# Maxima over the partitions in a cross-attention and soft-tree kernel: from GpSimd reductions to matmuls with a repeated weight column

## The chip, the cores and the metric

The kernel runs on one core of one Trainium2 chip. The metric is the device time of one execution in microseconds (us). A core has TensorE (PE, matmuls), VectorE (DVE), ScalarE (ACT), GpSimd (POOL) and SyncE (SP, which issues transfers); each runs its own instructions in order, and they wait for each other on semaphores.

## The reference

One layer of cross-attention and one soft decision tree on `x` of shape (2, 2048, 512), all in float32:

```
x = x + cross_attention(layernorm(x), ctx)      # ctx: (2, 77, 512), 16 heads of 32
x = x + soft_tree(layernorm(x))

cross_attention: Q = xn @ W_Q + b_Q; K, V from ctx; softmax(Q K^T / sqrt(32)) V @ W_O + b_O
soft_tree:       gate = sigmoid((xn @ Wq^T) @ routers^T)          # 255 inner nodes, depth 8
                 leaf_prob = product of gates along each path      # 256 leaves
                 out = (leaf_prob @ leaf_values) @ Wout^T + Wout_b
```

## The kernel before

The 4096 rows are 32 tiles of 128 rows (`NT = 32`, `TPB = 16` of them in each batch entry). All of `x` stays on chip. Float32 matmuls are avoided in the tiles: each operand is written as a high and a low float16 half, and three of the four products are summed (`PASSES`). For that a weight matrix is first scaled by its largest absolute value, so that it fits float16.

That largest value is needed for six operands: `W_Q` (with `b_Q`), K, V, `W_O`, the folded gates `Wq^T routers^T` (`G_`), and the folded leaf values (`LV_`). `absmax` on DVE (L618) takes the maximum along each partition's row into one column of `am`. `all_max` on POOL (L1139) makes from it the maximum over the 128 partitions and writes it into a column of `ar`, on every partition: ten instructions, since four of the operands have two parts. `scale_of` on DVE (L612 to L614) joins two parts, and forms the scale `sc` and its inverse `ar`. ACT then writes the scaled high halves (`high_half`, L955), and DVE or POOL the low halves.

The work is three stretches. The **start** (profile time 0 to about 88) loads weights, projects K (L327) and V (L334), folds the gates (L345) and brings the first tiles into the pipeline. The **attention part** (to about 440) runs `body(i)` for tile i in four groups `g` of four heads: scores (L356), softmax, transposed probabilities (L369), their product with V (L381), and in between, for other tiles, the transposes of the normalised rows (L394), the Q projection (`q_chunks`, L405), the transposes of the context (L418) and the output projection (L430). Iterations -2 to 1, 16, 17 and 30 up are written out, the others are hardware loops. The **tree part** runs `body_b(j)` for pairs of tiles: transposes (`b_x_T`, L536), logits (L552), tanh and the product along the tree, transposes of the leaf probabilities (L566) and their product with the leaf values (`b_mix`, L580).

The order of instructions on each engine is written out by hand in `body` and `body_b`. POOL's list for tile i holds the low halves of the context (L1183), `rstd` of tile i+2 (L1162, L1164), the low halves of Q of tile i+1 (`q_low`, L1170), on which the scores of tile i+1 wait, and those of the normalised rows (L1174). The reductions stand between these: two before everything, K and V at i = -2, the output weights at i = 0, the gates at i = 16, the leaf values at j = 1. PSUM has eight banks: scores in 0 and 1, transposed probabilities in 2 and 3, the product with V in 4 and 5, all transposes in 6 (`tr_bank`), the Q and output projections in 7.

Of the kernel before, what the change touches and what calls it, by code (L numbers as in the profile page):

```python
# [22 lines left out]
ALU = mybir.AluOpType  # L23
ACT = mybir.ActivationFunctionType
AX_X = mybir.AxisListType.X
RMAX = bass.bass_isa.ReduceOp.max

P = 128
B, L, S, D = 2, 2048, 77, 512
H, DK = 16, 32  # L30
KC = D // P
# [21 lines left out]
def build(nc, x, ctxT, W_Q, b_Q, W_K, b_K, W_V, b_V, W_O, b_O, Wq, routersT, leafvT, WoutT, Wout_b,  # L53
          eye, eye16, ones_cols, out):
    ctx = ExitStack()
    with ctx:
# [3 lines left out]
        def sem(name):  # L60
            return ctx.enter_context(nc.semaphore(name))
# [93 lines left out]
        absmax_done, allmax_done, scale_step = sem("absmax_done"), sem("allmax_done"), sem("scale_step")  # L155
# [39 lines left out]
        def chunked(w):  # L195
            return w.rearrange("(c p) n -> p c n", p=P)
# [60 lines left out]
        def _(sp):  # L257
            sp.dma_start(cT[:], chunked(ctxT)).then_inc(cT_in, 16)
            for m in range(KC):
                ms = slice(m * P, (m + 1) * P)  # L260
                sp.dma_start(wk_f[:, :, ms], chunked(W_K)[:, :, ms]).then_inc(wk_in[m], 16)
# [5 lines left out]
            sp.dma_start(ident16[:], eye16).then_inc(consts_set, 16)  # L267
            sp.dma_start(ident[:], eye).then_inc(consts_set, 16)
# [52 lines left out]
        def _(pe):  # L321

            pe.wait_ge(cT_in, 16)
# [6 lines left out]

            pe.wait_ge(wv_in, 16)
# [5 lines left out]
            pe.wait_ge(consts_set, 32)  # L337
# [97 lines left out]
            def body(i, par, b, b_before):  # L435
                if isinstance(i, int) and i == 0:
                    gates([0])
# [19 lines left out]
                for g in range(NG):  # L457
# [28 lines left out]
                    if g == 1 and has(i, 1):  # L486
                        if isinstance(i, int) and i == -1:
                            pe.wait_ge(lo_set[WQ_], KC)
                        q_chunks(i + 1, [0, 1])
                    if g == 2:  # L490
                        if has(i, 1):
                            q_chunks(i + 1, [2])
                        if has(i, -1):
                            ctx_T(i - 1, 0)
                        if has(i, 1):
                            q_chunks(i + 1, [3])
                        if has(i, -1):
                            ctx_T(i - 1, 1)
# [58 lines left out]
            def b_leaf_T(p):  # L557
                if isinstance(p, int) and p == 0:
                    pe.wait_ge(cxT_ready, NT)
                wait(pe, lpl_done, p + 1)  # L560
                wait(pe, lT_ready, p)
                for t in range(2):
                    for a in range(2):
                        for c in range(LC):
                            at = ((t * 2 + a) * LC + c) * P
                            mm = nc.tensor.transpose(tr_bank[:, at:at + P], lph[:, t, a, c * P:(c + 1) * P], ident16[:])  # L566
                mm.then_inc(lT_mm, 1)
# [16 lines left out]
            def body_b(j, par, q):  # L584
                if isinstance(j, int) and j == 0:
                    return
                if has_b(j, -2):
                    b_leaf_T(j - 2)
                if has_b(j, 0):
                    b_logits(j, par)  # L590
                if has_b(j, 1):
                    b_x_T(j + 1)
                if has_b(j, -2):
                    b_mix(j - 2)
# [5 lines left out]
        def _(dve):  # L600
# [8 lines left out]
            def scale_of(c, *, also=None):  # L609

                if also is not None:
                    step(nc.vector.tensor_tensor(ar[:, c:c + 1], ar[:, c:c + 1], ar[:, also:also + 1], ALU.max))  # L612
                step(nc.vector.tensor_scalar(ar[:, c:c + 1], ar[:, c:c + 1], 1e-30, 1.0 / TARGET, ALU.max, ALU.mult))
                nc.vector.reciprocal(sc[:, c:c + 1], ar[:, c:c + 1]).then_inc(scale_set[c], 1)  # L614
                dve.wait_ge(scale_set[c], 1)
# [16 lines left out]
            dve.wait_ge(allmax_done, 2)  # L632
            scale_of(WQ_, also=6)
# [13 lines left out]
            def keys_scale():  # L647
                dve.wait_ge(allmax_done, 3)
                scale_of(K_)

                nc.vector.scalar_tensor_tensor(dq[:, DQ_EXP:DQ_EXP + 1], ar[:, WQ_:WQ_ + 1], DK ** -0.5,
                                               ar[:, K_:K_ + 1], ALU.mult, ALU.mult)
# [19 lines left out]
            def values_scale():  # L672
                dve.wait_ge(allmax_done, 4)
                scale_of(V_)
# [10 lines left out]
            def output_weights_scale():  # L685
                dve.wait_ge(allmax_done, 6)
                scale_of(WO_, also=7)
                nc.vector.scalar_tensor_tensor(dq[:, DQ_OUT:DQ_OUT + 1], ar[:, V_:V_ + 1], 1.0,
                                               ar[:, WO_:WO_ + 1], ALU.mult, ALU.mult)
# [5 lines left out]
            def gates_scale():  # L695
                dve.wait_ge(allmax_done, 8)
                scale_of(G_, also=7)
                nc.vector.tensor_scalar(dq[:, DQ_TANH:DQ_TANH + 1], ar[:, G_:G_ + 1], 0.5, None, ALU.mult)
# [86 lines left out]
            def body(i, par, b, b_before):  # L785
                if isinstance(i, int) and i == -2:
                    query_weights_low([0, 1])
                for g in range(NG):
# [10 lines left out]
                    if isinstance(i, int) and i == 0 and g == 2:  # L799
                        output_weights_scale()  # L800
# [37 lines left out]
                    if isinstance(i, int) and i == TPB + 1:  # L838
                        if g == 0:
                            gates_scale()  # L840
                        else:
                            gates_low(g - 1)
                            if g == 3:
                                gates_low(3)
# [19 lines left out]
            def leaf_values_split():  # L864
                dve.wait_ge(allmax_done, 10)
                scale_of(LV_, also=7)
# [81 lines left out]
        def _(act):  # L948
# [69 lines left out]
            def body(i, par, b, b_before):  # L1018
                for g in range(NG):
# [29 lines left out]
                    if isinstance(i, int) and i == TPB + 1:  # L1049
                        high_half(G_, g_s[:, 0, g, 0:NI], gf[:, g, :]).then_inc(hi_set[G_], 1)  # L1050
# [78 lines left out]
        def _(pool):  # L1129
# [7 lines left out]
            def all_max(col, count):  # L1137
                pool.wait_ge(absmax_done, count)
                nc.gpsimd.partition_all_reduce(ar[:, col:col + 1], am[:, col:col + 1], P, RMAX).then_inc(allmax_done, 1)  # L1139

            all_max(WQ_, 1)
            all_max(6, 2)

# [41 lines left out]
            def body(i, par, b, b_before):  # L1185
# [6 lines left out]
                if isinstance(i, int) and i == 0:  # L1192
                    all_max(WO_, 5)
                    all_max(7, 6)
                if has(i, 2):
                    rstd_of(i + 2)
                if isinstance(i, int) and i == TPB:
                    all_max(G_, 7)
                    all_max(7, 8)
# [14 lines left out]
                if isinstance(i, int) and i == -2:  # L1214
                    all_max(K_, 3)
                    columns_of_ones()
                    all_max(V_, 4)
# [25 lines left out]
            def body_b(j, par, q):  # L1243
                if has_b(j, 2):
                    b_rstd_of(j + 2)
                if isinstance(j, int) and j == 1:
                    all_max(LV_, 9)
                    all_max(7, 10)
                if has_b(j, 2):
                    b_x_low(j + 2)  # L1250
# [31 lines left out]
```

## Time and profile before

Median of three runs: 577.27 us (575.13 to 578.05).

| | |
|---|---|
| profiled execution, its own time | 577.78 us |
| its span, first to last instruction | 576.0 us |
| mean granted TensorE clock | 0.94 of full speed |
| busy: PE / DVE / ACT / POOL | 493.3 (86%) / 434.5 (75%) / 337.9 (59%) / 261.7 (45%) |
| DMA in the first slice of 14.4 us | 278 GB/s |
| chain that ended last | PE 46%, issue 24%, DVE 12%, POOL 7%, ACT 6% |

The busy share of PE in 40 slices of 14.4 us, in tenths, and the granted clock below it:

```
PE   4658179999999999955999999999999559999996
PEclk9777759999999999996999999999999869999999
```

A 9 is 90% or more. There are three places where PE is not full: the first seven slices, two slices near 250 to 275 us, and two near 450 to 470.

### The profile page before, as it was taken

What the parts mean: (1) busy time and instruction counts of PE and PEld (TensorE: products, weight loads), DVE (VectorE), ACT (ScalarE), POOL (GpSimd) and SP (SyncE); (2) the same over time, 40 slices, a digit from 0 to 9 for tenths busy, and PEclk for the clock granted to TensorE, in tenths of its full rate; (3) what the DMA queues carried; (4) which work ended last, traced back from release to release, by engine and by line L of the source; (5) the groups of instructions that cost most, each with busy time, mean ns of one, the idle gap of its engine ahead of it and who ended that gap; (6) DMA issues with size and microseconds to landing.
All of it is one profiled execution on the core that took longest, in us unless ns stands there. A gap on an engine that the chain in (4) does not pass through costs nothing.

```text
span 576.0 us, 15789 instructions
## 1 busy us (share of the span) xinstructions
PE 493.3 (86%) x5412; PEld 373.3 (65%) x5412; DVE 434.5 (75%) x1032; ACT 337.9 (59%) x610; POOL 261.7 (45%) x382
## 2 busy tenths in 40 slices
PE   4658179999999999955999999999999559999996
PEld 4157158788788688743768878878855446666662
DVE  1445377988988988953998898898975547888874
ACT  1224155666666666632666666666656649888872
POOL 5114165555555555523555455455543244454420
PEclk9777759999999999996999999999999869999999
DMA  9901950000000000000000000000000001111113
GB/s 278 326 1 19 346 206 2 2 0 0 0 0 0 0 0 0 0 1 1 2 2 0 1 0 0 0 0 0 1 2 1 2 1 73 75 74 73 73 76 144
DMA packets 16102, 25.64 MB, mean 45 GB/s; under 512 B 6268, under 2 KB 9980, under 8 KB 15178
## 3 DMA queue, kind: packets, MB, share of 16 engines
q1 hardware_dynamic: 15786, 25.27, 12.3%
q8 instruction: 17, 0.28, 0.2%
q14 instruction: 11, 0.09, 0.0%
q10 hardware_dynamic: 288, 0.00, 0.0%
HBM read 16.57 MB, written 8.39 MB: 43 GB/s over the span
## 4 chain that ended last, share of the span: by engine, by line
PE 46%; issue 24%; DVE 12%; POOL 7%; ACT 6%; DMA 1%; DVEq 1%; SPq 0%; ACTq 0%; POOLq 0%
PE bank L405 14%; PE bank L430 8%; PE bank L369 6%; PE bank L381 5%; PE bank L356 4%; DVE cT L770 3%; ACT pr L993 3%; POOL xnh L1241 3%; DVE df L742 2%; PE bank L394 2%; PE bank L580 1%; DMA wq_f<-in_W_Q 1%; PE bank L552 1%; PE bank L418 1%; POOL rstd L1232 1%
## 5 line engine op out<-in xcount | busy, mean ns | idle before, releaser
L993 ACT ACTIVATE pr<-df,dq 128x308 f32<-128x308 f32 x128 | 70.8, 553 | 73.9 <-DVE df L742 73.9
L405 PE MATMUL bank<-xT,wq_s 128*128 128x128 f16 x1536 | 105.3, 224 | 2.7 <-ACT xT L987 2.6
L356 PE MATMUL bank<-kd,qT 128*128 128x308 f16 x384 | 73.1, 300 | 30.4 <-POOL qT L1170 30.4
L430 PE MATMUL bank<-wo_s,v_room 128*128 128x512 f16 x384 | 93.8, 380 | 0.9 <-ACT v_room L1010 0.7
L405 PEld LDWEIGHTS bank<-xT,wq_s 128*128 128x128 f16 x1536 | 92.2, 100 | 3.5 <-ACT xT L987 2.3
L999 ACT ACTIVATE pT<-bank 103x384 f16<-103x384 f32 x128 | 62.8, 491 | 34.4 <-PE bank L369 28.0
L1183 POOL TENSOR_TENSOR cxh<-cx,cxh 128x256 f16<-128x256 f32 x64 | 43.4, 678 | 74.7 <-ACT cxh L1005 74.6
L369 PE MATMUL bank<-ident,pr 128*103 128x128 f32 x384 | 66.4, 283 | 11.7 <-ACT pr L993 11.7
L734 DVE TENSOR_REDUCE mx<-bank 128x4 f32<-128x308 f32 x128 | 60.1, 469 | 17.8 <-PE bank L356 17.3
L748 DVE TENSOR_TENSOR pT<-bank,pT 103x384 f16<-103x384 f32 x128 | 69.5, 543 | 4.7 <-ACT pT L999 4.6
L369 PEld LDWEIGHTS bank<-ident,pr 128*103 128x103 f32 x384 | 52.4, 172 | 24.9 <-ACT pr L993 13.0
L1170 POOL TENSOR_TENSOR qT<-cT,qT 128x256 f16<-128x256 f32 x64 | 43.2, 677 | 47.2 <-DVE qT L777 40.2
L356 PEld LDWEIGHTS bank<-kd,qT 128*128 128x128 f16 x384 | 33.9, 99 | 44.4 <-POOL qT L1170 24.1
L742 DVE TENSOR_TENSOR df<-bank,mx 128x308 f32<-128x308 f32 x128 | 59.6, 466 | 3.8
L1241 POOL TENSOR_TENSOR xnh<-xn,xnh 128x512 f16<-128x512 f32 x32 | 37.6, 1178 | 45.1 <-ACT xnh L1076 38.2
L381 PE MATMUL bank<-vd,pT 103*128 103x66 f16 x1152 | 57.2, 195 | 0.0
L381 PEld LDWEIGHTS bank<-vd,pT 103*128 103x128 f16 x1152 | 51.5, 99 | 6.5 <-issue 5.1
L430 PEld LDWEIGHTS bank<-wo_s,v_room 128*128 128x128 f16 x384 | 33.3, 98 | 32.3 <-issue 1.1
L1174 POOL TENSOR_TENSOR xnh<-xn,xnh 128x512 f16<-128x512 f32 x32 | 37.7, 1178 | 30.3 <-ACT xnh L982 30.3
L552 PE MATMUL bank<-g_s,xT 128*128 128x255 f16 x384 | 46.4, 279 | 2.5 <-ACT xT L1081 2.5
L580 PE MATMUL bank<-lv_s,v_room 128*128 128x512 f16 x192 | 44.8, 383 | 4.3 <-DVE wk_f L900 3.6
L552 PEld LDWEIGHTS bank<-g_s,xT 128*128 128x128 f16 x384 | 37.7, 100 | 8.1 <-ACT xT L1081 2.7
(103 smaller groups left out, 816.1 us busy)
## 6 DMA issues: line engine op xcount, KB each, us to landing
out_x<-wk_f SPq DMA_DIRECT2D x15, 512.0 KB, 2.6
xs<-in_x SPq DMA_DIRECT2D x7, 1024.0 KB, 12.3
wk_f<-in_W_K SPq DMA_DIRECT2D x4, 256.0 KB, 4.6
wq_f<-in_W_Q SPq DMA_DIRECT2D x1, 1024.0 KB, 8.1
wv_f<-in_W_V SPq DMA_DIRECT2D x1, 1024.0 KB, 9.9
xs<-in_x SPq DMA_DIRECT2D x2, 512.0 KB, 10.6
wo_f<-in_W_O SPq DMA_DIRECT2D x1, 1024.0 KB, 12.2
fq_f<-in_Wq SPq DMA_DIRECT2D x1, 1024.0 KB, 11.9
```

The source lines that it names most:

```text
L356: mm = nc.tensor.matmul(s_bank(n2(g)), qT[:, par, a, g, :], kd[:, b, w, g, :], start=(a == w == 0), stop=(w == 1))
L369: mm = nc.tensor.transpose(pT_bank(n2(g))[:, c * P:(c + 1) * P], pr[:, n2(g), c * CR:(c + 1) * CR], ident[:])
L381: mm = nc.tensor.matmul(o_bank(g // 2)[:, at:at + 2 * VW], pT[0:CR, n2(g), a, c * P:(c + 1) * P], vd[0:CR, c, b, w, g, :, :], start=(g % 2 ...
L405: mm = nc.tensor.matmul(qw_bank[:, m * P:(m + 1) * P], wq_s[:, w, k, m * P:(m + 1) * P], xT[:, 0, at:at + P], start=(n == k == 0), stop=(n ...
L430: mm = nc.tensor.matmul(qw_bank, cxT[:, at:at + P], wo_s[:, w, k, :], start=(k == a == w == 0), stop=(k == KC - 1 and w == 1))
L552: mm = nc.tensor.matmul(bank[:, 2 + par, t * 256:t * 256 + NI], xT[:, t, at:at + P], g_s[:, w, k, 0:NI], start=(n == k == 0), stop=(n == 2 ...
L734: nc.vector.tensor_reduce(mx[:, g % 2, :], s_of(g), AX_X, ALU.max).then_inc(max_done, 1)
L742: nc.vector.tensor_tensor(df[:, g % 2, :].rearrange("p (h s) -> p h s", h=HG), s_of(g), mx[:, g % 2, :].unsqueeze(2).to_broadcast([P, HG, ...
L748: nc.vector.tensor_tensor(pT[0:CR, g % 2, 1, :], pT_bank(g % 2), pT[0:CR, g % 2, 0, :], ALU.subtract).then_inc(pTl_done, 1)
L993: nc.scalar.activation(pr[:, g % 2, 0:GS], df[:, g % 2, :], ACT.Exp, scale=dq[:, DQ_EXP:DQ_EXP + 1]).then_inc(exp_done, 1)
L999: nc.scalar.activation(pT[0:CR, g % 2, 0, :], pT_bank(g % 2), ACT.Copy).then_inc(pTh_done, 1)
L1241: nc.gpsimd.tensor_tensor(xnh[:, t, 1, :], xn[:, t, :], xnh[:, t, 0, :], ALU.subtract).then_inc(b_xnl, 1)
```

## The change

The ten GpSimd reductions go. In their place PE multiplies the column of maxima, repeated 128 times as the weights, with the identity matrix: column n of the result is `am[n]` on every partition. DVE takes the maximum over the 128 (or, for two parts side by side, 256) columns in PSUM. `spread_max` stands in PE's list at six places, behind a wait for `absmax`.

```diff
@@ SP
             sp.dma_start(cT[:], chunked(ctxT)).then_inc(cT_in, 16)
+            sp.dma_start(ident[:], eye).then_inc(consts_set, 16)
+            sp.dma_start(ident16[:], eye16).then_inc(consts_set, 16)
             for m in range(KC):       # W_K, then W_Q, W_V, x, b_V, ones
...
-            sp.dma_start(ident16[:], eye16).then_inc(consts_set, 16)
-            sp.dma_start(ident[:], eye).then_inc(consts_set, 16)
@@ PE
+            def spread_max(at, cols, count):
+                pe.wait_ge(absmax_done, count)
+                for n, col in enumerate(cols):
+                    mm = nc.tensor.matmul(bank[:, at, n * P:(n + 1) * P], am[:, col:col + 1].to_broadcast([P, P]), ident[:],
+                                          start=True, stop=True)
+                mm.then_inc(allmax_mm, 1)
...
+            pe.wait_ge(consts_set, 32)
+            spread_max(6, [WQ_, 6], 2)
             pe.wait_ge(wv_in, 16)     # the V projection
...
             def body(i, par, b, b_before):
+                if isinstance(i, int) and i == -2:
+                    spread_max(0, [K_], 3)
+                    spread_max(2, [V_], 4)
...
                         q_chunks(i + 1, [0, 1])
+                        if isinstance(i, int) and i == 0:
+                            spread_max(6, [WO_, 7], 6)
+                        if isinstance(i, int) and i == TPB + 1:
+                            spread_max(6, [G_, 7], 8)
...
                         if has(i, -1):
+                            if isinstance(i, int) and i == TPB + 1:
+                                pe.wait_ge(gates_scaled, 1)
                             ctx_T(i - 1, 0)
...
             def b_leaf_T(p):
                 if isinstance(p, int) and p == 0:
-                    pe.wait_ge(cxT_ready, NT)
+                    pe.wait_ge(scale_set[LV_], 1)
...
+                if isinstance(j, int) and j == 1:
+                    pe.wait_ge(cxT_ready, NT)
+                    spread_max(6, [LV_, 7], 10)
                 if has_b(j, 0):
                     b_logits(j, par)
@@ DVE
-            def scale_of(c, *, also=None):
-                if also is not None:
-                    step(nc.vector.tensor_tensor(ar[:, c:c + 1], ar[:, c:c + 1], ar[:, also:also + 1], ALU.max))
+            def scale_of(c, at, cols, count):
+                dve.wait_ge(allmax_mm, count)
+                step(nc.vector.tensor_reduce(ar[:, c:c + 1], bank[:, at, 0:cols * P], AX_X, ALU.max))
...
-                    if isinstance(i, int) and i == 0 and g == 2:
+                    if isinstance(i, int) and i == 0 and g == 3:
                         output_weights_scale()
...
-                    if isinstance(i, int) and i == TPB + 1:
-                        if g == 0:
-                            gates_scale()
-                        else:
-                            gates_low(g - 1)
-                            if g == 3:
-                                gates_low(3)
+                    if isinstance(i, int) and i == TPB + 1 and g == 1:
+                        gates_scale()
+                    if isinstance(i, int) and i == TPB + 1 and g == 3:
+                        for k in range(KC):
+                            gates_low(k)
@@ ACT
-                    if isinstance(i, int) and i == TPB + 1:
-                        high_half(G_, g_s[:, 0, g, 0:NI], gf[:, g, :]).then_inc(hi_set[G_], 1)
+                    if isinstance(i, int) and i == TPB + 1 and g >= 2:
+                        for k in (2 * g - 4, 2 * g - 3):
+                            high_half(G_, g_s[:, 0, k, 0:NI], gf[:, k, :]).then_inc(hi_set[G_], 1)
@@ POOL
-            def all_max(col, count):
-                pool.wait_ge(absmax_done, count)
-                nc.gpsimd.partition_all_reduce(ar[:, col:col + 1], am[:, col:col + 1], P, RMAX).then_inc(allmax_done, 1)
-            all_max(WQ_, 1)
-            all_max(6, 2)
...
-                    all_max(K_, 3)
                     columns_of_ones()
-                    all_max(V_, 4)
...
-                    all_max(WO_, 5)           # at i == 0
-                    all_max(7, 6)
-                    all_max(G_, 7)            # at i == TPB
-                    all_max(7, 8)
-                    all_max(LV_, 9)           # at j == 1
-                    all_max(7, 10)
```

## Rows read from the trace of the kernel before

**Rows 1.** Waits: who waited for whom; total us, times, longest us.
```profile
POOL ar L1139 <- issue: 33.3, 5, 9.5
POOL veps L1162 <- issue: 27.8, 3, 12.5
```

**Rows 2.** POOL's timeline, start; start us, us, what, [idle before <- releaser].
```profile
26.14 0.18 POOL L1162 TENSOR_TENSOR veps<-mv,eps 128x1 f32<-128x1 f32 x1 [8.22 <-issue]
...
57.31 0.72 POOL L1139 PARTITION_ALL_REDUCE ar<-am  x2 [5.81 <-issue]
70.50 0.18 POOL L1162 TENSOR_TENSOR veps<-mv,eps 128x1 f32<-128x1 f32 x1 [12.47 <-issue]
```

**Rows 3.** POOL's timeline, behind the gates' and the leaf values' reductions.
```profile
264.67 1.29 POOL L1170 TENSOR_TENSOR qT<-cT,qT 128x256 f16<-128x256 f32 x2 [6.96 <-issue]
...
464.27 2.61 POOL L1241 TENSOR_TENSOR xnh<-xn,xnh 128x512 f16<-128x512 f32 x2 [6.86 <-issue]
```

**Rows 4.** PE's timeline, start, and one group of scores later.
```profile
14.46 8.79 PE L334 MATMUL bank<-wv_f,cT 128*77 128x512 f32 x16 [2.81 <-DMA wv_f<-in_W_V]
...
29.62 1.01 PE L394 MATMUL bank<-ident,xnh 128*128 128x128 f16 x8 [6.37 <-POOL xnh L1174]
31.41 5.17 PE L405 MATMUL bank<-xT,wq_s 128*128 128x128 f16 x48 [0.78 <-ACT xT L987]
...
45.73 0.93 PE L356 MATMUL bank<-kd,qT 128*128 128x308 f16 x3 [7.37 <-POOL qT L1170]
46.45 5.36 PE L345 MATMUL bank<-rt_f,fq_f 128*128 128x255 f32 x16
...
52.81 1.89 PE L345 MATMUL bank<-rt_f,fq_f 128*128 128x255 f32 x8
...
72.06 0.95 PE L356 MATMUL bank<-kd,qT 128*128 128x308 f16 x3 [10.87 <-POOL qT L1170]
...
242.00 0.56 PE L356 MATMUL bank<-kd,qT 128*128 128x308 f16 x3
```

**Rows 5.** DVE's timeline, `q_bias` of three tiles (i = 2, 16, 19).
```profile
88.50 0.69 DVE L770 TENSOR_TENSOR cT<-bank,bq_c 128x512 f32<-128x512 f32 x1 [1.68 <-PE bank L405]
...
239.78 0.69 DVE L770 TENSOR_TENSOR cT<-bank,bq_c 128x512 f32<-128x512 f32 x1 [0.53 <-PE bank L405]
...
286.94 0.69 DVE L770 TENSOR_TENSOR cT<-bank,bq_c 128x512 f32<-128x512 f32 x1 [0.67 <-PE bank L405]
```

**Rows 6.** PE's timeline, tree part.
```profile
445.89 2.78 PE L552 MATMUL bank<-g_s,xT 128*128 128x255 f16 x24
...
452.57 4.46 PE L552 MATMUL bank<-g_s,xT 128*128 128x255 f16 x24 [2.54 <-ACT xT L1081]
466.94 1.89 PE L536 MATMUL bank<-ident,xnh 128*128 128x128 f16 x16 [9.91 <-POOL xnh L1241]
...
554.99 1.07 PE L536 MATMUL bank<-ident,xnh 128*128 128x128 f16 x16 [0.17 <-POOL xnh L1241]
```

**Rows 7.** Costliest groups: count, then busy us, mean ns, idle before.
```profile
L369 PE MATMUL bank<-ident,pr 128*103 128x128 f32 x384 | 66.4, 283 | 11.7 <-ACT pr L993 11.7
```

**Rows 8.** DVE's timeline, maximum over the second half of the leaf values, in PSUM.
```profile
449.66 0.68 DVE L618 TENSOR_REDUCE am<-bank 128x1 f32<-128x512 f32 x1
```

**Rows 9.** SP's queue: the issue of one identity matrix.
```profile
6.96 0.70 SPq L267 DMA_DIRECT2D ident<-in_eye  x1
```

**Rows 10.** DVE's timeline, start.
```profile
13.80 0.15 DVE L618 TENSOR_REDUCE am<-bq_c 128x1 f32<-128x4 f32 x1
...
21.88 0.18 DVE L718 BATCH_NORM_AGGREGATE mv<-st 128x2 f32<-128x6 f32 x1
...
29.44 1.22 DVE L618 TENSOR_REDUCE am<-vf 77x1 f32<-77x1024 f32 x1
...
60.15 0.68 DVE L770 TENSOR_TENSOR cT<-bank,bq_c 128x512 f32<-128x512 f32 x1
```

**Rows 11.** Busy us (instructions) by engine in a stretch, granted clock, DMA share, GB/s.
```profile
80.00:88.00 8.00, 7.04 (x72) 6.61 (x71) 3.65 (x9) 4.77 (x10) 3.93 (x6) 0.53 0.03 10
```

More of the change, by code:

```diff
@@ L25 @@
 AX_X = mybir.AxisListType.X
-RMAX = bass.bass_isa.ReduceOp.max
 P = 128
@@ L154, in build @@
         kf_done, vf_done = sem("kf_done"), sem("vf_done")
-        absmax_done, allmax_done, scale_step = sem("absmax_done"), sem("allmax_done"), sem("scale_step")
+        absmax_done, allmax_mm, scale_step = sem("absmax_done"), sem("allmax_mm"), sem("scale_step")
+        gates_scaled = sem("gates_scaled")
         hi_set = [sem(f"hi_set{n}") for n in range(6)]
@@ L336, in _ @@
             mm.then_inc(v_mm, 1)
-            pe.wait_ge(consts_set, 32)
             def gates(ms):
@@ L631, in _ @@
             absmax(6, bq_c[:])
-            dve.wait_ge(allmax_done, 2)
-            scale_of(WQ_, also=6)
+            scale_of(WQ_, 6, 2, 1)
             nc.vector.tensor_scalar(bq_c[:], bq_c[:], sc[:, WQ_:WQ_ + 1], None, ALU.mult).then_inc(bq_scaled, 1)
@@ L647, in keys_scale @@
             def keys_scale():
-                dve.wait_ge(allmax_done, 3)
-                scale_of(K_)
+                scale_of(K_, 0, 1, 2)
                 nc.vector.scalar_tensor_tensor(dq[:, DQ_EXP:DQ_EXP + 1], ar[:, WQ_:WQ_ + 1], DK ** -0.5,
@@ L672, in values_scale @@
             def values_scale():
-                dve.wait_ge(allmax_done, 4)
-                scale_of(V_)
+                scale_of(V_, 2, 1, 3)
             def values_low(b):
@@ L685, in output_weights_scale @@
             def output_weights_scale():
-                dve.wait_ge(allmax_done, 6)
-                scale_of(WO_, also=7)
+                scale_of(WO_, 6, 2, 4)
                 nc.vector.scalar_tensor_tensor(dq[:, DQ_OUT:DQ_OUT + 1], ar[:, V_:V_ + 1], 1.0,
@@ L695, in gates_scale @@
             def gates_scale():
-                dve.wait_ge(allmax_done, 8)
-                scale_of(G_, also=7)
-                nc.vector.tensor_scalar(dq[:, DQ_TANH:DQ_TANH + 1], ar[:, G_:G_ + 1], 0.5, None, ALU.mult)
+                scale_of(G_, 6, 2, 5)
+                nc.vector.tensor_scalar(dq[:, DQ_TANH:DQ_TANH + 1], ar[:, G_:G_ + 1], 0.5, None, ALU.mult).then_inc(gates_scaled, 1)
             def gates_low(k):
@@ L864, in leaf_values_split @@
             def leaf_values_split():
-                dve.wait_ge(allmax_done, 10)
-                scale_of(LV_, also=7)
+                scale_of(LV_, 6, 2, 6)
                 nc.vector.tensor_scalar(dq[:, DQ_MIX:DQ_MIX + 1], ar[:, LV_:LV_ + 1], 1.0 / ROOT, None,
@@ L1191, in body @@
                     output_weights_low([2])
-                if isinstance(i, int) and i == 0:
-                    all_max(WO_, 5)
-                    all_max(7, 6)
                 if has(i, 2):
                     rstd_of(i + 2)
-                if isinstance(i, int) and i == TPB:
-                    all_max(G_, 7)
-                    all_max(7, 8)
                 if isinstance(i, int) and i == 1:
@@ L1245, in body_b @@
                     b_rstd_of(j + 2)
-                if isinstance(j, int) and j == 1:
-                    all_max(LV_, 9)
-                    all_max(7, 10)
                 if has_b(j, 2):
```

## The prediction, made before the result was known

> **What bounds the kernel now.** I read the table of waits first. GpSimd (POOL) stands idle ahead of its reductions for 33.3 us in five stretches, and ahead of `veps` for 27.8 us in three, each put down to "issue", that is, to nothing that the profile can name [rows 1]. POOL's own timeline shows what the stretches have in common: each lies where POOL goes from ordinary TENSOR_TENSOR work to PARTITION_ALL_REDUCE or back. Two reductions take 0.72 us together, but 5.81 us of idleness stand before them and 12.47 us behind them [rows 2]. The same happens in the middle (6.96 us behind the gates' pair) and after the attention part (6.86 us behind the leaf values' pair) [rows 3]. With these two the idle time around reductions is 33.3 + 27.8 + 6.96 + 6.86 = 74.9 us.
>
> These gaps hold the others up. The scores of tile 0 started at 45.73 after 7.37 us in which TensorE (PE) waited for POOL's `qT`, those of tile 1 at 72.06 after 10.87 us [rows 4]. After the gates' pair, three tiles took 286.94 - 239.78 = 47.16 us, where the 14 tiles from 88.50 to 239.78 took 10.81 each [rows 5]; the excess is 47.16 - 3 x 10.81 = 14.7 us. In the second part PE waited 9.91 us at 466.94 for POOL's `xnh` [rows 6]. Between those places PE bounds the tiles, and the change does not touch them.
>
> **The change part by part.** The sum is made against the profiled execution: 577.78 us, a span of 576.0 and 1.78 around it. That is 0.5 above the median of 577.27.
>
> *Removed.* Ten reductions, 0.36 us each, and, if the gaps are the price of changing between the two kinds of work, all 74.9 us of them, since afterwards POOL has one kind only. Much of that is hidden or replaced by what is late next, so I follow the path through each of three places.
>
> The Trainium skill (GPSIMD Engine Reference, section 2.1, Instruction dispatch) says that the first call of a freshly loaded POOL kernel pays about 6 us of code loading that no profile instruction shows. The trace agrees: 5.81 us ahead of the pair [rows 2]. The page names no price for the way back, for which the trace shows 6.9 to 12.5 us [rows 2, 3]; by the page alone only the gaps ahead of reductions would go.
>
> *The price of one new maximum.* A matmul here is the size of the fp32 transposes of L369 (128 columns moving), 283 ns each [rows 7]. Two of them with weight loads and hand-over I put at 0.6 us. VectorE (DVE) then reads 256 or 128 columns of PSUM; 512 take 0.68 us [rows 8], so 0.45 at most lies near, with 0.68 as upper end. Whether a weight that repeats one column loads as fast, no row shows: from nothing more to double, 0 to 0.3 us a maximum. Two to three short steps of 0.2 follow as before.
>
> The Trainium skill's GPSIMD Engine Reference also advises POOL for a reduction along partitions (section 4.1, Engine selection). Taken by the instruction alone that would hold: 0.36 us against some 1.1 here, so ten times 0.7, 7 us slower. The gaps decide otherwise.
>
> *Start.* The two identity matrices are issued ahead of the weights; one issue takes 0.70 us of SP's queue [rows 9], so `W_K` is issued 1.4 us later, but the transfers queue on bytes from then on, and 96 KB more are 0.3 us at the 278 GB/s of the profile page's first slice: I take 0.5 for W_Q and W_V, with 0 and 1.4 as ends. The maximum of `b_Q`, done at 13.95 [rows 10], then ends at 14.45, the spread at 15.05. Behind this wait on PE stands the V projection, which started at 14.46 when its weights landed [rows 4], now at 15.05. It lasts 8.79, to 23.84. This becomes the bound, since W_Q's scale comes 2.5 us earlier and LayerNorm's `rstd` no longer waits from the aggregate's end at 22.06 to 26.14 [rows 2, 10]. The bias add and the maximum over V take 1.2 us each [rows 10]: 26.3. PE waits for it in order, with x_T(0) queued behind; the spread ends at 26.9. From x_T's start at 29.62 to the Q projection took 1.8 us, so that starts at 28.7 instead of 31.41, and ends after the same 5.17 us at 33.9 [rows 4]: the PE idleness ahead of it is short, but I count on the low clock there as before. From `q_bias` to the scores takes 2.22 us where POOL is free (239.78 to 242.00) [rows 4, 5], so the scores of tile 0 start at 36.1. **Gain 9.6.**
>
> The 16 gate matmuls behind them took 5.36 us, after idleness and at the lower clock; eight later ones took 1.89, so 16 take 3.8 [rows 4]. PE will then have been busy since 28.7. **Gain 1.6.** SP's moves of V into `vd` start earlier by as much as V's halves do, so they are no later than now relative to their use.
>
> Tile 1: `q_bias` started at 60.15 [rows 10], behind the output weights' scale, which itself waited for POOL's pair at 57.31 [rows 2]. The scale now stands one group later, its spread behind the first half of the Q projection; DVE does a row maximum and a subtraction in the meantime, so I put `q_bias` 1.1 us earlier. Scores follow 2.22 later, at 61.3 instead of 72.06. **Gain 10.8.**
>
> From there to the next `q_bias` at 88.50 took 16.4 us, partly at the lower of the two levels (1.2 GHz of 2.4): in 80 to 88 PE was busy 7.04 us at 0.53 granted [rows 11]. At the full clock that would save some 3.3, and somewhat less before 80, where PE waits for DVE's `keys_low(1)` and for ScalarE's output weights, which remain. POOL's four halves of output weights then crowd ahead of `q_low(2)`, which I put at 1 us. **Gain 2.8**, from 0 to 5. Start in all: 24.8, with 20 to 29 as ends.
>
> *Gates.* Of the excess of 14.7 us something stays. New on PE: a spread of 0.35 and the wait for `gates_scaled` ahead of ctx_T(16), with the last quarter of the Q projection and a group of scores queued behind. DVE reaches the scale just after the spread ends, so PE's wait is near nothing. The four high halves on ScalarE now come two to a group and delay `cxT` by about 1 us, on which `project` waits; the four low halves come at the end of one group on DVE, 1.9 us, of which DVE's idleness in a tile covers perhaps half. With 0.4 for the two maxima as now, 3 stay (1.2 to 5.2). **Gain 11.7.**
>
> *Leaf values.* Here the change puts a wait where PE had none. The logits of pair 1 ran at 445.89 [rows 6]. Now PE waits in front of them for the maximum over the second half of the leaf values, which ends at 449.66 + 0.68 = 450.34 [rows 8]; behind it stand these logits and x_T(2), and ScalarE and DVE wait for the logits. The spread ends at 450.94. After 5 us of idleness I expect the lower clock: after 2.54 us of it 24 such matmuls took 4.46 us instead of 2.78 [rows 6]. So the logits end at 455.4 and x_T(2) follows. A pair takes (554.99 - 466.94)/12 = 7.34 us [rows 6], and scale and split of the leaf values add about 1.4, because leaf_T(0) now waits for that scale with the next logits behind it. x_T(3) starts at 464.1, where it started at 466.94. **Gain 2.8**, from -1 to 6: nearly all of the removed gap is paid again by PE.
>
> Sum: 24.8 + 11.7 + 2.8 = 39.3; 577.78 - 39.3 = 538.5, and against the median shown **538 us**.
>
> **Rivals.**
> - *The new PE waits cost what the gap did.* At the leaf values the clock stays low longer, or DVE's order delays the maximum further, and that place gains nothing or loses 1; gates keep 5.2. Time 538 + 3.8 + 2.2 = 544. For it: an in-order PE and 5 us of waiting. Against it: at 452.57 the lower clock cost 1.7 us in all [rows 6].
> - *Only the way in goes.* POOL's return to ordinary work pays for something of its own and goes on paying. Then 33.3 - 9.5 (the first gap, most of it waiting for W_Q) = 23.8 go, and 5.1 + 1.7 at the leaf values and 3 at the gates are added: 577 - 14 = 563. Against it: the eight stretches of the table of waits and the two in the middle all touch a reduction, and a way back that costs without a way in would need a cause of its own [rows 1, 3]. The Trainium skill's GPSIMD Engine Reference (section 2.1), which prices the way in alone, would point to this rival.
> - *Slower.* The gaps are POOL's own instruction supply and stay in place when the reductions go; PE's waits for maxima come on top, 5.1 + 1.7 + 3 = 9.8 us: 587. It decides if less than 9.8 of the 74.9 us leave the path. Against it: all long "issue" gaps lie at the ten reductions and none elsewhere [rows 1].
> - *More goes.* V's chain at the start overlaps better than I lay it out and the Q projection of tile 0 runs at the full clock (2.2 us less), the crowding on POOL does not happen, and the leaf values gain 6: 538 - 2.2 - 2.2 - 3.2 - 4 = 526.
>
> **How the numbers follow.** Forecast 0.80, PE's waits 0.06, only the way in 0.05, slower 0.03, more goes 0.06. The ends of the three places added (start -4.8 and +4.2, gates -2.2 and +1.8, leaf values -3.8 and +3.2) give 549 and 529; that holds the forecast and the first rival, and leaves out nearly all of the other 0.14. A measurement of this kernel can tell about 0.5% from no change. Faster by over that: 0.96; slower 0.03; within it 0.01.
>
> **What would show it.** Right: no idle row of POOL over 4 us put down to issue; W_Q's scale near 16; the V projection from about 15 and x_T(0) close behind a spread at 27; scores of tile 0 near 36 and of tile 1 near 50; gates' three tiles in some 35.5 us; at the leaf values PE idle some 5 us ahead of the logits of pair 1 and `L552` there slower than 2.78. Wrong: a long POOL gap that remains; fp32 spreads of a microsecond or more; a tile in the steady part that is not 10.8 us long, which would mean that something changed that I hold to be untouched.

## The result, and the profile after

The changed kernel takes **538.86 us** (median of 4 runs, 538.26 to 539.86); the kernel before took 576.63 (575.13 to 578.05) on the same chip. The ratio is 0.9347, 95% interval [0.9317, 0.9377]: 6.5% faster. The forecast was 538. The profiled execution spans 536.6 us (before 576.0), so 39.4 us are to be placed.

From the page of the kernel after: the busy time by engine, then the tenths of PE and of its granted clock in 40 slices, now 13.4 us wide.

```profile
PE 489.1 (91%) x5432; PEld 370.4 (69%) x5432; DVE 437.8 (82%) x1034; ACT 337.2 (63%) x610; POOL 257.4 (48%) x372
...
PE   4695899999999999999999999999996699999996
...
PEclk9998699999999999999999999999999899999999
```

PE does the same work, and 20 small matmuls more for the maxima, in a span 39 us shorter. The hole in the middle is gone, that of the leaf values remains, smaller.

POOL's table of waits in the kernel after, its longest totals (who waited for whom; total us, times, longest). No row over 0.3 us is left that is put down to issue, against the two of [rows 1]; `veps` now waits for DVE.

```profile
POOL cxh L1190 <- ACT cxh L1018: 72.1, 35, 6.4
POOL qT L1177 <- DVE qT L793: 47.9, 62, 3.3
POOL xnh L1240 <- ACT xnh L1090: 46.5, 29, 8.8
POOL veps L1169 <- DVE mv L734: 37.1, 32, 12.6
```

PE's timeline in the kernel after, the start (start, length, what, idle before and its releaser). It answers to [rows 4]; L327 is the spread, L344 the V projection, L414 the Q projection, L365 the scores, L378 the transposed probabilities.

```profile
15.19 0.68 PE L327 MATMUL bank<-ident,am 128*128 128x128 f32 x4 [1.90 <-DVE am L639]
15.82 7.09 PE L344 MATMUL bank<-wv_f,cT 128*77 128x512 f32 x16
...
25.87 0.61 PE L403 MATMUL bank<-ident,xnh 128*128 128x128 f16 x8
27.26 2.84 PE L414 MATMUL bank<-xT,wq_s 128*128 128x128 f16 x48 [0.78 <-ACT xT L1000]
...
32.36 0.55 PE L365 MATMUL bank<-kd,qT 128*128 128x308 f16 x3 [0.47 <-POOL qT L1177]
...
46.14 0.56 PE L365 MATMUL bank<-kd,qT 128*128 128x308 f16 x3 [1.71 <-POOL qT L1177]
...
49.33 1.01 PE L403 MATMUL bank<-ident,xnh 128*128 128x128 f16 x8 [1.03 <-POOL xnh L1181]
...
54.10 0.96 PE L378 MATMUL bank<-ident,pr 128*103 128x128 f32 x3 [2.99 <-ACT pr L1006]
...
56.52 2.74 PE L414 MATMUL bank<-xT,wq_s 128*128 128x128 f16 x24 [0.96 <-ACT xT L1000]
```

The scores of tile 0 begin 45.73 - 32.36 = 13.4 us earlier, those of tile 1 72.06 - 46.14 = 25.9 us.

DVE's timeline in the kernel after: `q_bias` (L786) of tiles 2, 16 and 19, as in [rows 5], and between them the gates' maximum (L633).

```profile
63.43 0.69 DVE L786 TENSOR_TENSOR cT<-bank,bq_c 128x512 f32<-128x512 f32 x1 [1.64 <-PE bank L414]
...
214.67 0.69 DVE L786 TENSOR_TENSOR cT<-bank,bq_c 128x512 f32<-128x512 f32 x1 [0.54 <-PE bank L414]
...
234.46 0.41 DVE L633 TENSOR_REDUCE ar<-bank 128x1 f32<-128x256 f32 x1
...
249.35 0.69 DVE L786 TENSOR_TENSOR cT<-bank,bq_c 128x512 f32<-128x512 f32 x1 [1.04 <-PE bank L414]
```

The start gained 88.50 - 63.43 = 25.1 us. The 14 tiles behind it took 214.67 - 63.43 = 151.2 us, as before (151.3): the steady part is untouched. The three tiles with the gates take 249.35 - 214.67 = 34.7 us, an excess of 34.7 - 3 x 10.8 = 2.3 us against 14.7 before: 47.16 - 34.68 = 12.5 us gained.

PE's timeline in the kernel after at the leaf values, which answers to [rows 6] (L570 logits, L584 transposes of the leaf probabilities).

```profile
413.32 0.68 PE L327 MATMUL bank<-ident,am 128*128 128x128 f32 x4 [4.41 <-DVE am L639]
413.84 4.45 PE L570 MATMUL bank<-g_s,xT 128*128 128x255 f16 x24
...
423.60 0.62 PE L584 MATMUL bank<-ident,bv_room 128*128 128x128 f16 x8 [4.42 <-DVE sc L635]
424.06 4.45 PE L570 MATMUL bank<-g_s,xT 128*128 128x255 f16 x24
```

PE's 9.91 us of waiting has become two waits of 4.4, and the logits behind each take 4.45 us for 2.78. What is left for this place, by difference, is about 1.8 us (39.4 - 25.1 - 12.5).

### The profile page after: what moved, and what is told of

The parts are those of the page before. It is cut to its first block, busy times and chain, and to the rows that moved or that the text cites. A ratio compares the mean times of both kernels' runs of the same rounds, so it can differ in the third digit from the quotient of the medians.

```text
span 536.6 us, 15805 instructions
## 1 busy us (share of the span) xinstructions
PE 489.1 (91%) x5432; PEld 370.4 (69%) x5432; DVE 437.8 (82%) x1034; ACT 337.2 (63%) x610; POOL 257.4 (48%) x372
## 4 chain that ended last, share of the span: by engine, by line
PE 54%; issue 15%; DVE 14%; ACT 7%; POOL 5%; DMA 2%; DVEq 1%; SPq 1%; ACTq 0%; POOLq 0%
PE bank L414 16%; PE bank L439 8%; PE bank L378 7%; PE bank L390 6%; PE bank L365 5%; DVE cT L786 4%; ACT pr L1006 3%; DVE df L758 3%; PE bank L570 3%; PE bank L403 2%; POOL xnh L1240 2%; DMA wq_f<-in_W_Q 2%; ACT xnh L1090 2%; POOL rstd L1231 1%; PE bank L427 1%
## 5 line engine op out<-in xcount | busy, mean ns | idle before, releaser
L414 PE MATMUL bank<-xT,wq_s 128*128 128x128 f16 x1536 | 102.9, 221 | 1.8 <-ACT xT L1000 1.7
L414 PEld LDWEIGHTS bank<-xT,wq_s 128*128 128x128 f16 x1536 | 89.8, 99 | 2.4 <-ACT xT L1000 1.3
L378 PE MATMUL bank<-ident,pr 128*103 128x128 f32 x384 | 65.8, 281 | 11.2 <-ACT pr L1006 11.2
L365 PE MATMUL bank<-kd,qT 128*128 128x308 f16 x384 | 72.0, 297 | 2.2 <-POOL qT L1177 2.2
L378 PEld LDWEIGHTS bank<-ident,pr 128*103 128x103 f32 x384 | 51.6, 170 | 24.5 <-ACT pr L1006 13.0
L570 PE MATMUL bank<-g_s,xT 128*128 128x255 f16 x384 | 48.0, 285 | 0.0
L365 PEld LDWEIGHTS bank<-kd,qT 128*128 128x128 f16 x384 | 33.8, 99 | 15.7 <-POOL qT L1177 2.3
L570 PEld LDWEIGHTS bank<-g_s,xT 128*128 128x128 f16 x384 | 38.5, 102 | 5.7
## 6 DMA issues: line engine op xcount, KB each, us to landing
xs<-in_x SPq DMA_DIRECT2D x2, 512.0 KB, 10.8
fq_f<-in_Wq SPq DMA_DIRECT2D x1, 1024.0 KB, 13.4
```

Of the source, the lines that this page charges most:

```text
L365: mm = nc.tensor.matmul(s_bank(n2(g)), qT[:, par, a, g, :], kd[:, b, w, g, :], start=(a == w == 0), stop=(w == 1))
L378: mm = nc.tensor.transpose(pT_bank(n2(g))[:, c * P:(c + 1) * P], pr[:, n2(g), c * CR:(c + 1) * CR], ident[:])
L414: mm = nc.tensor.matmul(qw_bank[:, m * P:(m + 1) * P], wq_s[:, w, k, m * P:(m + 1) * P], xT[:, 0, at:at + P], start=(n == k == 0), stop=(n ...
L570: mm = nc.tensor.matmul(bank[:, 2 + par, t * 256:t * 256 + NI], xT[:, t, at:at + P], g_s[:, w, k, 0:NI], start=(n == k == 0), stop=(n == 2 ...
```

## Experiments

The theory is that of the prediction: GpSimd pays for each change between ordinary work and reductions, and the way out of each reduction was on the path. Ratios are to the kernel before, measured beside each.

**Two reductions put back.** The changed kernel, with two spare reductions at the place of the old gates' pair (`spare_reduction` is one `partition_all_reduce` of one column, as in the kernel before, into a column that nobody reads):

```diff
+                if isinstance(i, int) and i == TPB:
+                    pool.wait_ge(absmax_done, 6)
+                    spare_reduction()
+                    pool.wait_ge(spare_done, 1)
+                    spare_reduction()
```

> The changed kernel with two extra reductions back to back on POOL at tile 16, whose result nobody reads and which wait for nothing. Theory (POOL pays for changing between reductions and ordinary work): a gap of about 6 us ahead of them and 7 us behind them in POOL's timeline, q_low(17) late by some 12 us, time near 551 us. Rival (the gaps were waits for the maxima or for other engines): the pair costs its own 0.7 us, time near 539 us.

Measured: 555.17 us (551.5 to 556.92), ratio 0.9619 [0.9563, 0.9675]; the span is 15.0 us longer than that of the changed kernel. POOL's timeline there, then PE's row that waited:

```profile
231.13 0.83 POOL L1153 PARTITION_ALL_REDUCE ar<-am  x2 [5.74 <-issue]
239.38 1.29 POOL L1181 TENSOR_TENSOR qT<-cT,qT 128x256 f16<-128x256 f32 x2 [7.42 <-issue]
...
240.10 0.95 PE L366 MATMUL bank<-kd,qT 128*128 128x308 f16 x3 [12.37 <-POOL qT L1181]
```

Nothing reads the results, yet both gaps are back, and PE waits 12.37 us for the `qT` behind them. Between the two reductions, with a semaphore wait there, no gap appears. 0.83 us of instructions cost 15.

**One ordinary instruction between them.**

```diff
                     spare_reduction()
                     pool.wait_ge(spare_done, 1)
+                    nc.gpsimd.tensor_tensor(ar[:, 7:8], ar[:, 6:7], eps[:, 0:1], ALU.add).then_inc(spare_done, 1)
+                    pool.wait_ge(spare_done, 2)
                     spare_reduction()
```

> The same two extra reductions with one ordinary addition of one column between them. Theory (a price per change of kind): two more gaps of 6 to 7 us, time near 564 us, 13 us over the run with the two back to back. Rival (a price per place or per reduction): as the run with two back to back, near 551 us.

Measured: 569.67 us (565.98 to 570.41), ratio 0.9853 [0.9807, 0.9899]; 14.5 us over the run without the add, 16.7 in the spans. POOL's timeline:

```profile
233.71 0.38 POOL L1153 PARTITION_ALL_REDUCE ar<-am  x1 [5.83 <-issue]
241.27 0.18 POOL L1209 TENSOR_TENSOR ar<-ar,eps 128x1 f32<-128x1 f32 x1 [7.18 <-issue]
247.31 0.38 POOL L1153 PARTITION_ALL_REDUCE ar<-am  x1 [5.86 <-issue]
254.67 1.29 POOL L1181 TENSOR_TENSOR qT<-cT,qT 128x256 f16<-128x256 f32 x2 [6.98 <-issue]
```

An add of one column (0.18 us) adds two more gaps, 7.18 and 5.86. The price is per change between TENSOR_TENSOR and a reduction, in both directions, and not per reduction.

Not every change of instruction pays. In the kernel before, six COPY instructions stood between the reductions of K and V. POOL's timeline there:

```profile
35.47 0.38 POOL L1139 PARTITION_ALL_REDUCE ar<-am  x1 [6.00 <-issue]
35.73 0.91 POOL L1150 COPY vd<-oc 128x8 f16<-128x8 f16 x6
36.53 0.41 POOL L1139 PARTITION_ALL_REDUCE ar<-am  x1
```

Neither side of the copies shows a gap; the next came at the first TENSOR_TENSOR, 7.15 us to 44.09. What sets COPY apart from TENSOR_TENSOR here was not tried.

**Why one way back took 12.47 us.** In the kernel before, the burst of x loads is held back until the output weights' reductions are over (the expectation calls them the first two; they are the pair at 57.31 of [rows 2]):

```diff
+            sp.wait_ge(cx_done, 4)
             for q in range(2, NQ):
                 sp.dma_start(xs[:, q * XQ * D:(q + 1) * XQ * D], x_v[q]).then_inc(x_in[q], 16)
```

> The kernel before, with one wait more on SP: the burst of x loads that runs while GpSimd returns from its first two reductions is held back until those are done. It separates two readings of the 12.47 us that the return to GpSimd's ordinary work took there, where other returns took about 7. If busy transfers lengthen the return, it falls to about 7 us and the whole to about 571 us (576.6 less the 5.5). Rival: the return is that long for another cause, such as two reductions in one stay, and then it keeps 12 us and the time stays at 576.6, or rises a little since x comes later.

Measured: 592.34 us (590.89 to 594.28), ratio 1.0258 [1.022, 1.0295]. The gap shrank: at the row that answers to the last one of [rows 2] it is 7.67 us, and the DMA share from 58 to 70 is 0.01. The windows below it are those of the kernel before, beside its way back of 12.47 us and beside its first one, 8.22 us to 26.14 [rows 2] (busy us by engine, granted clock, DMA share, GB/s).

```profile
64.64 0.18 POOL L1163 TENSOR_TENSOR veps<-mv,eps 128x1 f32<-128x1 f32 x1 [7.67 <-issue]
```

```profile
16.00:24.00 8.00, 7.24 (x13) 1.99 (x12) 4.11 (x10) 3.67 (x8) 0.72 (x2) 0.80 1.04 372
...
58.00:70.00 12.00, 1.62 (x22) 1.13 (x19) 3.90 (x13) 2.73 (x5) 0.03 (x1) 0.73 0.94 343
```

The time rose: the wait held the loads until 90.35 us, far longer than meant, and PE then stood idle for 18.37 us, to 111.82, because DVE waited for rows of x that had not come. `q_bias` of tile 2 was 6.4 us earlier (82.08 for 88.50), that of tile 3 12.3 later. So these six loads lengthened this way back by 12.47 - 7.67 = 4.8 us. The share of busy transfers alone does not set the price: it was 1.04 beside the first way back, which took 8.22. What else made this one longer is open, and so is what it is worth, since the loads cannot wait.

**The leaf spread two steps later on PE.**

```diff
-                if isinstance(j, int) and j == 1:
-                    pe.wait_ge(cxT_ready, NT)
-                    spread_max(6, [LV_, 7], 10)
                 if has_b(j, 0):
                     b_logits(j, par)
                 if has_b(j, 1):
                     b_x_T(j + 1)
+                if isinstance(j, int) and j == 1:
+                    pe.wait_ge(cxT_ready, NT)
+                    spread_max(6, [LV_, 7], 10)
```

> The changed kernel with the leaf values' spread moved on PE from ahead of the logits of pair 1 to behind x_T(2). Theory (the wait in PE's order pays back the removed gap, here and in the low clock after it): the 4.4 us idle stretches ahead of the spread and ahead of leaf_T(0) shrink, the logits of pairs 1 and 2 run in 2.8 us instead of 4.45, x_T(3) comes some 7 us earlier, time near 532 us. Rival (DVE's and ScalarE's work at that place bounds it anyway): within 1 us of 538.9.

Measured: 532.88 us (531.79 to 533.69), ratio 0.9233 [0.9202, 0.9264]. PE's timeline there:

```profile
408.32 2.78 PE L570 MATMUL bank<-g_s,xT 128*128 128x255 f16 x24
...
412.91 0.68 PE L327 MATMUL bank<-ident,am 128*128 128x128 f32 x4 [0.90 <-DVE am L639]
416.42 1.03 PE L584 MATMUL bank<-ident,bv_room 128*128 128x128 f16 x8 [2.83 <-DVE sc L635]
417.25 5.20 PE L570 MATMUL bank<-g_s,xT 128*128 128x255 f16 x24
```

The first wait falls from 4.41 to 0.90 us and its logits run at the full clock; 6 us gained. The expected 2.78 us for the second logits was a miss: PE still waits 2.83 us for the scale, and they took 5.20, at a granted clock of 0.50 in 416 to 420.

**`keys_low(1)` one tile earlier on DVE.** In the changed kernel these four instructions stand behind tile 1's first scores; here they move to tile 0's second group:

```diff
+                    if isinstance(i, int) and i == 0 and g == 1:
+                        keys_low(1)
...
-                if isinstance(i, int) and i == 0:
-                    keys_low(1)
```

> The changed kernel with the four low halves of K for batch entry 1 (keys_low(1), 4.68 us on DVE beside a busy POOL) moved from the end of tile 0 to the end of its group 1, where DVE idles for 1.4 us and POOL is free. Theory (this block on DVE leaves PE idle from 50 to 54 us, after which PE runs at the low clock until 62): the four take about 2.3 us, PE's idle stretch goes, the third Q projection runs at the full clock, q_bias(2) comes 4 us earlier, time near 535 us. Rival (the work is only shifted; ScalarE's output weights and POOL set the pace of tile 1): 538 to 540 us.

Measured: 534.4 us (533.33 to 534.93), ratio 0.9255 [0.9225, 0.9284]. The same four instructions, on DVE in the changed kernel and in this one:

```profile
47.65 4.68 DVE L678 SCALAR_TENSOR_TENSOR kd<-kf,sc,kd 32x308 f16<-32x308 f32 x4
```

```profile
41.53 2.22 DVE L678 SCALAR_TENSOR_TENSOR kd<-kf,sc,kd 32x308 f16<-32x308 f32 x4
...
58.85 0.69 DVE L786 TENSOR_TENSOR cT<-bank,bq_c 128x512 f32<-128x512 f32 x1 [0.65 <-PE bank L414]
```

They take half as long, and `q_bias` of tile 2 comes at 58.85 instead of 63.43. In the changed kernel POOL works beside them from 48.00 on without a pause, in the moved place it waits for `mv` from 39.2 to 44.94.

The Trainium skill (SBUF — State Buffer, section "SBUF: two separate sides") says that GpSimd and a VectorE instruction with two operands in SBUF exclude each other for a whole instruction. These rows agree: 4.68 us beside POOL, whose instructions there read two operands in SBUF too, and 2.22 without.

**Nine spare products in PE's idle stretch,** to see what the clock costs between the scores of tile 1 and the third Q projection:

```diff
+                    if g == 1 and isinstance(i, int) and i == 1:
+                        for n in range(9):
+                            nc.tensor.matmul(qw_bank[:, 0:P], ident[:], ident[:], start=True, stop=True)
```

> The changed kernel with nine spare products of 128 columns on TensorE, into a bank that nobody reads, in the idle stretch at 51 to 54 us ahead of the transposition of tile 1's probabilities. It separates the two causes of the 0.85 us lost between the scores of tile 1 and the third gate. If the low granted clock that follows the idle stretch costs most of it, the third Q projection falls from 2.74 us to about 1.5 us, the third gate comes 2 to 3 us earlier, and the time is about 536 us. Rival: VectorE's long keys_low(1) beside GpSimd alone sets the end of the stretch, the products only fill time in which TensorE waits, and the time stays at 538.9 us.

Measured: 539.81 us (537.61 to 541.62), ratio 0.9356 [0.9311, 0.9401]: no gain. PE's timeline, then its windows:

```profile
48.29 0.56 PE L365 MATMUL bank<-kd,qT 128*128 128x308 f16 x3 [1.70 <-POOL qT L1180]
...
52.56 3.56 PE L483 MATMUL bank<-ident 128*128 128x128 f32 x18
56.26 0.57 PE L378 MATMUL bank<-ident,pr 128*103 128x128 f32 x3
...
58.69 2.59 PE L414 MATMUL bank<-xT,wq_s 128*128 128x128 f16 x24 [1.57 <-ACT xT L1003]
```

```profile
52.00:54.00 2.00, 2.00 (x12) 1.86 (x10) 1.97 (x2) 0.00 (x0) 2.00 (x2) 0.51 0.98 401
...
56.00:58.00 2.00, 0.98 (x14) 0.72 (x12) 1.36 (x5) 1.72 (x4) 0.67 (x1) 1.00 1.02 430
58.00:60.00 2.00, 1.31 (x14) 1.32 (x15) 0.95 (x3) 2.00 (x5) 0.00 (x0) 0.72 0.99 418
```

The products themselves ran at 0.51 though PE was busy throughout, the clock rose to 1.00 behind them and fell again, and the Q projection still took 2.59 us. The transposed probabilities come 56.26 - 48.29 = 7.97 us after the scores of tile 1, and 54.10 - 46.14 = 7.96 without the products: the rival holds, DVE's block sets that point. The clock's own share was not separated by this run, since it could not be held up.

**Both moves together.** Edit: those of the two runs above.

> The two moves that gained when tried alone, together: keys_low(1) a tile earlier on VectorE (4.5 us alone) and the spread of the leaf's maxima behind the logits and the transposition that follow it on TensorE (6.0 us alone). They lie at opposite ends of the kernel, so by this account they add: 538.9 - 4.5 - 6.0 = about 528.5 us. Rival: they share a cause (the clock, or a buffer that comes free late between them) and the sum falls short, to 531 us or more.

Measured: 529.38 us (528.2 to 529.53), ratio 0.9169 [0.9135, 0.9202]; 9.5 us below the changed kernel, where the single gains add to 10.4. They add within what such runs differ by.

**The identity matrices from ScalarE's queue as well.**

```diff
@@ SP
-            sp.dma_start(ident[:], eye).then_inc(consts_set, 16)
-            sp.dma_start(ident16[:], eye16).then_inc(consts_set, 16)
@@ ACT
+            act.dma_start(ident[:], eye).then_inc(consts_set, 16)
+            act.dma_start(ident16[:], eye16).then_inc(consts_set, 16)
```

> As the run with both moves, and the two loads of the identity matrices are issued from ScalarE's queue and not ahead of the keys' weights on SP's. In the changed kernel W_Q landed at 12.70 us against 11.57 us in the kernel before, with two issues more in front of it. If those two issues are the cause, W_Q lands about 1 us earlier and the time falls by about 1 us more, to 527.5 us. Rival: the transfers themselves, not the issues, hold W_Q back, or its arrival isn't what the first stretch waits for, and the time stays at 528.5 us.

Measured: **526.71 us** (525.3 to 527.55), ratio 0.9133 [0.91, 0.9167], the fastest version run. DVE's first row in the changed kernel and in this one shows W_Q's landing:

```profile
12.70 2.29 DVE L639 TENSOR_REDUCE am<-wq_f 128x1 f32<-128x2048 f32 x1 [11.56 <-DMA wq_f<-in_W_Q]
```

```profile
10.95 2.29 DVE L637 TENSOR_REDUCE am<-wq_f 128x1 f32<-128x2048 f32 x1 [9.81 <-DMA wq_f<-in_W_Q]
```

W_Q lands 1.75 us earlier. The medians differ by 2.7 us, but the two intervals overlap, so more than the landing is not claimed.

**The leaf values' scale straight behind their maxima,** in the changed kernel and in the fastest one:

```diff
                     leaf_values_max()
+                    scale_of(LV_, 6, 2, 6)
                 if has_b(j, 0):
                     b_leaves(j)
...
             def leaf_values_split():
-                scale_of(LV_, 6, 2, 6)
```

> The changed kernel with one move on VectorE: the three steps that turn the spread leaf maxima into their scale stand straight behind the maxima, and no longer behind the eight small products of pair 1's leaves. In the changed kernel the spread is ready at 414.0 us, but the scale is made from 422.74 on, because VectorE in between waits for ScalarE, which waits for the logits that run behind the spread. If that order is what holds leaf_T(0) back to 423.60, it starts right behind x_T(2), near 419.2, the logits of pair 2 follow the copy of x_T(2) at about 421.9 instead of 424.06, and the time is about 536.7 us. Rival: what holds this place is the one wait of TensorE ahead of the logits of pair 1 with the low granted clock behind it; the scale only ends late beside it, and the time stays at 538.9 us.

> The kernel with all three moves (keys_low(1) earlier, the leaf spread late, the identity matrices loaded from ScalarE's queue), and the leaf values' scale made straight behind their maxima as well. There leaf_T(0) waited 2.84 us for that scale, to 410.17, and the logits of pair 2 behind it ran at the low granted clock, 4.37 us for 2.78. If the order on VectorE is the cause of both, leaf_T(0) starts near 407.5 and the logits run at the full clock: 526.7 less 2.7 to 4.3 us, about 523 us. Rival: VectorE now waits for the spread ahead of pair 1's leaves and hands these over a microsecond later, which gives the gain back: 526 us or more.

Measured: 539.95 us (538.53 to 540.22), ratio 0.9356 [0.9336, 0.9376], and 527.65 us (526.04 to 530.84), ratio 0.9154 [0.9135, 0.9173]. Neither gains. PE's timeline of the first:

```profile
419.69 0.61 PE L584 MATMUL bank<-ident,bv_room 128*128 128x128 f16 x8
422.54 2.79 PE L570 MATMUL bank<-g_s,xT 128*128 128x255 f16 x24 [2.23 <-ACT xT L1095]
...
432.64 4.33 PE L570 MATMUL bank<-g_s,xT 128*128 128x255 f16 x24 [2.46 <-ACT xT L1095]
```

The step did what was expected at its own place: `leaf_T(0)` at 419.69 (423.60), logits of pair 2 at 422.54 and at the full clock. But the logits of pair 3 then start at 432.64, where the changed kernel has them at 432.27. They wait for ACT's copy, ACT for POOL's `shift` (2.54 us), and DVE's statistics for it come no earlier (428.75 against 428.00). Behind this wait they run at the low clock, 4.33 us for 2.78. The gain is given back within one pair; my reading that DVE's order holds this place was wrong as to the time.

## Why the prediction was right, point by point

The total was right (538 for 538.86), and so was its mechanism: the gaps were the price of GpSimd's changes between TENSOR_TENSOR work and reductions, and three places of the path carried them. The two runs with spare reductions show the price directly, on the path at the middle place; for the start and the leaf values it is read from the timelines before and after. The rival in which only the way in goes is refuted by the absence of any issue row over 0.3 us, the slower one by the time.

The Trainium skill (GPSIMD Engine Reference, section 2.1, Instruction dispatch) prices the first call of freshly loaded code at about 6 us. The 5.74, 5.83 and 5.86 us ahead of the spare reductions agree; the 6.98 to 7.42 us on each way back show that ordinary work pays as well, which the page does not say.

- **Price of a new maximum: right.** Two spreads take 0.66 to 0.68 us together, and DVE's read of 256 columns 0.41 to 0.42 (forecast 0.6 and 0.45). Of the 0 to 0.3 us allowed for the repeated weight column at most 0.1 shows.
- **Start, 24.8 forecast, 25.1 measured: right in sum, by two errors that cancel.** "Gain 9.6" was 13.4. The V projection took 7.09 us and the first Q projection 2.84 us, for 8.79 and 5.17 taken over from [rows 4]. I had counted on the low clock for the Q projection; in this execution it was 1.00 from 12 to 48 us. That is not a property of the change alone: with the same code up to there, the Q projection took 4.08, 4.82, 4.09 and 4.47 us in the runs with two spare reductions, with the add between them, with the leaf spread moved and with `keys_low(1)` moved, and the V projection 8.79 in the one with both moves. "Gain 1.6" was 5.36 - 3.62 = 1.7, and "Gain 10.8" 25.9 - 13.4 - 1.7 = 10.8. How the sum splits is partly luck of this one execution: in four others (both runs with spare reductions, the leaf spread moved, the leaf scale moved) the scores of tile 0 began at 33.18 to 35.48, so that "Gain 9.6" was 10.3 to 12.6, "Gain 2.8" (next point) was 0.2 to 0.6, and the start gained 23.0 to 25.6, all against the one profile of the kernel before.
- **"Gain 2.8", from tile 1's scores to the next `q_bias`: wrong.** It was -0.9: 63.43 - 46.14 = 17.3 us against 16.4. I had taken a full clock for this stretch, since PE would not come from a long wait. But PE does stand idle in it, above all for a cause that I had named and let stand, `keys_low(1)`: 4.68 us on DVE, so that probabilities come late and PE waits 2.99 us at 54.10. From the transposes of the normalised rows on, the stretch is the old one: 63.43 - 49.33 = 14.10 us to `q_bias`, for 88.50 - 74.36 = 14.14 in the kernel before; the 0.9 us were lost ahead of them. PE's row in the kernel before, then the clock in the windows of the changed kernel:

```profile
74.36 1.01 PE L394 MATMUL bank<-ident,xnh 128*128 128x128 f16 x8 [0.21 <-POOL xnh L1174]
```

```profile
48.00:50.00 2.00, 0.97 (x16) 0.88 (x14) 1.94 (x3) 1.54 (x3) 2.00 (x2) 0.69 1.02 426
...
52.00:54.00 2.00, 0.00 (x0) 0.00 (x0) 1.94 (x6) 0.50 (x1) 1.34 (x1) 0.50 1.03 434
...
62.00:64.00 2.00, 2.00 (x30) 1.93 (x28) 0.57 (x1) 0.35 (x1) 1.17 (x2) 0.90 1.05 386
```

  PE's clock is at its lower level of 1.2 GHz from 50 to 62, as it was at 80 to 88 in [rows 11]. It fell before the wait of 2.99 us: it is 0.69 from 48 to 50, where PE had waited 1.71, 0.56 and 1.03 us between 44 and 49.33. With `keys_low(1)` moved it falls at the same place (0.53 from 48 to 50), but is back at 1.00 from 56 on. So the step that failed is the full clock in this term, and in these two executions the block on DVE did not bring the low clock about. What the block costs, with its wait and the longer low clock, that run shows: 4.5 us.
- **Gates, 11.7 forecast: right.** 12.5 by the excess that remains, 2.3 us where I had put 3.
- **Leaf values, 2.8 forecast, 1.8 left by difference: right in kind.** The new wait and the low clock came as described (PE idle 4.41 us for an expected 5, logits 4.45 for 4.46). The second wait, for the scale, was forecast at 1.4 us by its work alone; it was 4.42, and brought a second slow group of logits, so of the rival of PE's waits the part at the leaf values came about in kind, at less than its price. The run with the spread moved shows that the place of one wait in PE's list was worth 6 us.

## What to carry to other kernels

Look for idle time on GpSimd that the profile puts down to nothing, and for a change in the kind of instruction beside it: the cost of a rare reduction among TENSOR_TENSOR work was its change in and out, not its own 0.4 us, while COPY instructions beside it cost no change. When a wait is moved to an in-order engine that feeds the others, put it behind work that does not need it, here the difference of 6 us between two places a few lines apart. And a forecast that is right in sum is to be read term by term: two of the terms that were off here, the stretch behind tile 1's scores and the leaf values, pointed at 9.5 of the 12 us that two moves and another queue then gave.

## What the hardware showed that I had not expected

- GpSimd's way back to ordinary work costs more than the way in: 6.98 to 7.42 us against 5.74 to 5.86 around the spare reductions, and 12.47 us beside the burst of x loads, 7.67 at the same place without it.
- Six COPY instructions between two reductions brought no gap, one TENSOR_TENSOR add brought two (7.18 and 5.86 us).
- The same four DVE instructions took 4.68 us beside a busy GpSimd and 2.22 us beside an idle one; POOL's pair of output-weight halves took 2.73 us beside them and 2.26 without.
- The length of the first projections differs between executions of the same code (V projection 7.03 to 8.79 us, Q projection 2.84 to 4.82), by the granted clock (1.00 from 26 to 30 us in the changed kernel's profile, 0.50 in that of the run with the add between the reductions), so a single start time read from one profile is uncertain by some 3 us (scores of tile 0 at 32.36 to 35.48).
